# Five closing chunks split in dead columns of the last first-layer row, four kept in parts, and no chunks kept early in z

### Which function is being tuned?

```python
h = relu(adj @ (x @ W1) + b1)          # x: 8192 x 128
h = relu(adj @ (h @ W2) + b2)
x = layernorm(x + h)                   # over the 128 columns
```

### What does the change do?

Five chunks of the closing (the first of rows 0, 1, 5, 9 and 13) are loaded and split while the last first-layer row runs, into columns of `z` and `y` that are dead by then; their native form goes. The last four chunks of row 15 are split into dead columns of `z` when the first layer uses them, and stay there: the closing neither loads nor splits them again, and the native form of the one goes. Ten closing rows keep a native first chunk. The 40 chunks kept in `z` early are kept no more: each is loaded again when it is needed. Chunks that have such a place take no slot of the rings.

```diff
+AHEAD = [Ahead(0, "z", 0, 1), Ahead(1, "z", 2, 3), Ahead(5, "y", 0, 3), Ahead(9, "y", 4, 7), Ahead(13, "y", 8, 11)]
+KEPT = {(0, 0): ("z", 4), (0, 1): ("z", 6), (1, 0): ("z", 8), (1, 1): ("z", 10)}
+BEHIND = 14
...
-                    if kind == LAYER1 and kb // GROUP == phase and kb % GROUP < columns_kept(phase, blocks):
-                        place = ("z", half, kept_column(j, kb % GROUP, blocks))
-                    if kind == AGAIN and q == phase - 1 and kb % GROUP < columns_kept(q, blocks):
-                        place = ("z again", half, kept_column(j, kb % GROUP, blocks))
+                    if r == blocks - 1 and kind == LAYER1:
+                        home = KEPT[kb - (blocks - GROUP), half]
...
-            native = i == 0
-            place = ("y", 0, r) if native and r % HALF == 0 else None
+            home = {(a.row, 0): (a.where, a.column) for a in AHEAD}.get((r, i))
+            if r == blocks - 1:
+                home = KEPT[i // CHUNKS, i % CHUNKS]
...
+            n = self.last_of_column[a.freed_by] + BEHIND
...
+            self.ahead_at[n] = a
...
+            def load_ahead(a):
+                sp.wait_ge(a_used, plan.last_of_column[a.freed_by] + 1)
+                home = (a.where, a.column)
+                sp.dma_start(raw_at_home(home), a_t[a.row * in_dram + CHUNKS * (blocks - GROUP), :, :, :])\
+                    .then_inc(home_in[home], 16)
...
+            def round_ahead(a):
+                home = (a.where, a.column)
+                act.wait_ge(home_in[home], 16)
+                nc.scalar.copy(hi_at_home(home), raw_at_home(home)).then_inc(a_hi_made, 1)
...
-                if i > 0:
+                if plan.at[w, i] in plan.made:
                     round_chunk(plan.at[w, i])
...
-                        nc.tensor.matmul(total(s), lo_of[:, c.kb, k], a_hi[:, split[n] % HI, t, :],
+                        nc.tensor.matmul(total(s), lo_of[:, c.kb, k], hi(n)[:, t, :],
```

More of the change, by code:

```diff
@@ L26 @@
 LAYER1, FUSED, AGAIN, CLOSE = "layer1", "fused", "again", "close"
-Chunk = namedtuple("Chunk", "kind row kb half sums place native")
+Chunk = namedtuple("Chunk", "kind row kb half sums home native")
+Ahead = namedtuple("Ahead", "row where column freed_by")
+AHEAD = [Ahead(0, "z", 0, 1), Ahead(1, "z", 2, 3), Ahead(5, "y", 0, 3), Ahead(9, "y", 4, 7), Ahead(13, "y", 8, 11)]
+KEPT = {(0, 0): ("z", 4), (0, 1): ("z", 6), (1, 0): ("z", 8), (1, 1): ("z", 10)}
+BEHIND = 14
 def row_plan(phase, blocks):
@@ L50, in row_plan @@
     return plan + single[-2:]
[L53 to L59, removed]
 class Plan:
@@ L75, in __init__ @@
                 for half in range(CHUNKS):
-                    place = None
-                    if kind == LAYER1 and kb // GROUP == phase and kb % GROUP < columns_kept(phase, blocks):
-                        place = ("z", half, kept_column(j, kb % GROUP, blocks))
-                    if kind == AGAIN and q == phase - 1 and kb % GROUP < columns_kept(q, blocks):
-                        place = ("z again", half, kept_column(j, kb % GROUP, blocks))
-                    self.chunks.append(Chunk(kind, of, kb, half, sums, place, r == 0 and kb == 0))
+                    home = None
+                    if r == blocks - 1 and kind == LAYER1:
+                        home = KEPT[kb - (blocks - GROUP), half]
+                    self.chunks.append(Chunk(kind, of, kb, half, sums, home, r == 0 and kb == 0))
         self.closing = len(self.chunks)
@@ L93, in __init__ @@
         for r, i in self.order:
-            native = i == 0
-            place = ("y", 0, r) if native and r % HALF == 0 else None
+            home = {(a.row, 0): (a.where, a.column) for a in AHEAD}.get((r, i))
+            if r == blocks - 1:
+                home = KEPT[i // CHUNKS, i % CHUNKS]
             self.at[r, i] = len(self.chunks)
-            self.chunks.append(Chunk(CLOSE, r, blocks - GROUP + i // CHUNKS, i % CHUNKS, [("close", r)], place,
-                                     native))
+            self.chunks.append(Chunk(CLOSE, r, blocks - GROUP + i // CHUNKS, i % CHUNKS, [("close", r)], home,
+                                     i == 0 and home is None))
         self.first, self.last = {}, {}
@@ L118, in __init__ @@
             seen.add(s[-1])
-        self.split, self.loads = [], {}
-        self.kept_places = sorted({c.place for c in self.chunks if c.place and c.place[0] == "z"})
-        loaded = {}
-        for n, c in enumerate(self.chunks):
[L124 to L136, removed]
+        self.last_of_column = {c.kb: n for n, c in enumerate(self.chunks) if ("one", blocks - 1) in c.sums}
+        self.ahead_at = {}
+        for a in AHEAD:
+            n = self.last_of_column[a.freed_by] + BEHIND
+            while n in self.ahead_at:
+                n += 1
+            assert self.row_begins[-2] < n < self.closing
+            self.ahead_at[n] = a
+        self.slot, self.slot_users, self.ring, self.ring_users = {}, [], {}, []
+        self.made, self.made_ahead, split = {}, {}, 0
+        for n, c in enumerate(self.chunks):
+            if n in self.ahead_at:
+                split += 1
+                self.made_ahead[self.ahead_at[n].row] = split
+            if c.kind == CLOSE and c.home:
+                continue
+            if not c.home:
+                self.slot[n] = len(self.slot_users)
+                self.slot_users.append(n)
+            if c.native:
+                continue
+            if not c.home:
+                self.ring[n] = len(self.ring_users)
+                self.ring_users.append(n)
+            split += 1
+            self.made[n] = split
 def gnn_kernel(nc, a_t, x_t, w1, b1, w2, b2, ident, out):
@@ L141, in gnn_kernel @@
     plan = Plan(blocks)
-    chunks, split = plan.chunks, plan.split
+    chunks = plan.chunks
     in_dram = blocks * CHUNKS
@@ L166, in gnn_kernel @@
         size = blocks * BLOCK * mybir.dt.size(F32)
-        y_place = nc.alloc_sbuf_tensor_at("y_place", [P, blocks, BLOCK], F32, offset=base_of_y)
+        y_hi_place = nc.alloc_sbuf_tensor_at("y_hi_place", [P, blocks, BLOCK], F32, offset=base_of_y)
         x_again = nc.alloc_sbuf_tensor_at("x_again", [P, blocks, BLOCK], F32, offset=base_of_y + size)
-        z_place = [nc.alloc_sbuf_tensor_at(f"z_place{h}", [P, blocks, BLOCK], F32, offset=base_of_y + (2 + h) * size)
-                   for h in range(CHUNKS)]
+        z_lo_place = nc.alloc_sbuf_tensor_at("z_lo_place", [P, blocks, BLOCK], F32, offset=base_of_y + 3 * size)
         base_of_raw = base_of_y + 4 * size
@@ L198, in gnn_kernel @@
         a_in = [sem(f"a_in{s}") for s in range(RAW)]
-        kept_in = {place: sem(f"kept_in{place[1]}_{place[2]}") for place in plan.kept_places}
-        early_in = [sem(f"early_in{i}") for i in range(blocks // HALF)]
+        home_in = {home: sem("home_in_%s%d" % home) for home in
+                   [(a.where, a.column) for a in AHEAD] + list(KEPT.values())}
         a_hi_made, a_lo_made, a_used = sem("a_hi_made"), sem("a_lo_made"), sem("a_used")
@@ L210, in gnn_kernel, with raw, hi, lo @@
         stored = sem("stored")
-        def landed(n):
[L213 to L231, removed]
+        def raw(n):
+            return raw_at_home(chunks[n].home) if chunks[n].home else a_raw[:, plan.slot[n] % RAW, :, :]
+        def hi(n):
+            return hi_at_home(chunks[n].home) if chunks[n].home else a_hi[:, plan.ring[n] % HI, :, :]
+        def lo(n):
+            return lo_at_home(chunks[n].home) if chunks[n].home else a_lo[:, plan.slot[n] % RAW, :, :]
+        def raw_at_home(home):
+            where, c = home
+            return z_lo_place[:, c:c + HALF, :] if where == "z" else y_hi_place[:, c + HALF:c + 2 * HALF, :]
+        def hi_at_home(home):
+            where, c = home
+            return (z_hi if where == "z" else y_hi)[:, c:c + HALF, :]
+        def lo_at_home(home):
+            where, c = home
+            return z_lo[:, c:c + HALF, :] if where == "z" else y_hi[:, c + HALF:c + 2 * HALF, :]
+        def landed(n):
+            return home_in[chunks[n].home] if chunks[n].home else a_in[plan.slot[n] % RAW]
+        def landings(n):
+            return 16 if chunks[n].home else 16 * (plan.slot[n] // RAW + 1)
         def bank_of_y(kb, t):
@@ L255, in load, with load_x_again @@
                 c = chunks[n]
[L256 to L261, removed]
+                if c.home:
+                    sp.wait_ge(a_used, plan.last_of_column[c.home[1] + HALF - 1] + 1)
+                elif plan.slot[n] >= RAW:
+                    sp.wait_ge(a_used, plan.slot_users[plan.slot[n] - RAW] + 1)
                 sp.dma_start(raw(n), a_t[c.row * in_dram + CHUNKS * c.kb + c.half, :, :, :])\
                     .then_inc(landed(n), 16)
-            def load_early(column):
+            def load_x_again(column):
                 sp.wait_ge(a_used, plan.last_of_column[column] + 1)
@@ L285, in _ @@
                 while early and n > plan.last_of_column[early[0]] + RAW:
-                    load_early(early.pop(0))
```

(36 more changed lines are left out.)

### Where does the old version spend its time?

How to read it: one execution, slowest core, us unless ns; L and a number is a source line. 1 busy time by engine, 2 the same in 40 slices (tenths; PEclk the granted TensorE clock), 3 DMA queues, 4 the chain that set the end, 5 groups by cost and what they waited for, 6 DMA issues and landing times.

```text
span 1452.2 us, 16752 instructions
## 1 busy us (share of the span) xinstructions
PE 1441.9 (99%) x6438; PEld 1185.3 (82%) x6438; DVE 1050.4 (72%) x1030; ACT 870.7 (60%) x914; POOL 0.2 (0%) x4
## 2 busy tenths in 40 slices
PE   9999999999999999999999999999999999999998
PEld 7888888888888888888888888888888888888775
DVE  6888877777777776767667667667667667666887
ACT  5777766666565655555555555555555446545786
POOL 0000000000000000000000000000000000000000
PEclk9999999999999999999999999999999999999999
DMA  9998897879787887868878878868878788989996
GB/s 377 348 379 291 295 343 261 307 269 322 230 307 234 295 275 254 288 223 292 277 249 278 269 247 281 266 230 277 266 234 275 242 259 284 316 311 333 328 336 212
DMA packets 117150, 412.35 MB, mean 284 GB/s; under 512 B 13264, under 2 KB 13648, under 8 KB 117072
## 3 DMA queue, kind: packets, MB, share of 16 engines
q1 hardware_dynamic: 116928, 411.23, 82.5%
q10 hardware_dynamic: 144, 0.07, 0.0%
HBM read 407.05 MB, written 4.19 MB: 283 GB/s over the span
## 4 chain that ended last, share of the span: by engine, by line
PE 99%; DVE 0%; DMA 0%; ACT 0%; issue 0%; ACTq 0%
PE one L533 16%; PE one L535 16%; PE one L537 16%; PE again L537 8%; PE again L533 8%; PE again L535 8%; PE two L537 7%; PE two L535 7%; PE two L533 7%; PE again L529 2%; PE small L555 1%; PE small L544 1%; PE one L564 0%; DMA w_sb<-w 0%; PE one L529 0%; DVE a_lo L393 0%
## 5 line engine op out<-in xcount | busy, mean ns | idle before, releaser
L393 DVE TENSOR_TENSOR a_lo<-a_raw,a_hi 128x1024 fp32r<-128x1024 f32 x704 | 856.3, 1223 | 331.3 <-ACT a_hi L310 294.1
L310 ACT CAST a_hi<-a_raw 128x1024 fp32r<-128x1024 f32 x704 | 736.4, 1050 | 484.3 <-PE two L537 347.8
L533 PE MATMUL one<-a_hi,y_lo 128*128 128x512 f32 x1020 | 399.4, 392 | 1.3 <-DVE a_lo L393 1.3
L535 PE MATMUL one<-a_hi,y_hi 128*128 128x512 f32 x1020 | 397.0, 389 | 0.0
L537 PE MATMUL one<-a_lo,y_hi 128*128 128x512 f32 x1020 | 396.9, 389 | 0.0
L533 PEld LDWEIGHTS one<-a_hi,y_lo 128*128 128x128 f32 x1020 | 191.6, 188 | 40.7 <-issue 2.1
L537 PEld LDWEIGHTS one<-a_lo,y_hi 128*128 128x128 f32 x1020 | 191.5, 188 | 39.7
L535 PEld LDWEIGHTS one<-a_hi,y_hi 128*128 128x128 f32 x1020 | 191.6, 188 | 38.7
L533 PE MATMUL again<-a_hi,z_lo 128*128 128x512 f32 x544 | 219.3, 403 | 0.1
L537 PE MATMUL again<-a_lo,z_hi 128*128 128x512 f32 x544 | 212.0, 390 | 0.0
L535 PE MATMUL again<-a_hi,z_hi 128*128 128x512 f32 x544 | 211.8, 389 | 0.0
(11 more groups left out here) (46 smaller groups left out, 319.9 us busy)
## 6 DMA issues: line engine op xcount, KB each, us to landing
a_raw<-a_t SPq DMA_DIRECT2D x712, 512.0 KB, 5.0
z_place<-a_t SPq DMA_DIRECT2D x40, 512.0 KB, 5.0
side<-x_t SPq DMA_DIRECT2D x16, 256.0 KB, 7.9
x_again<-x_t SPq DMA_DIRECT2D x16, 256.0 KB, 5.3
y_place<-a_t SPq DMA_DIRECT2D x8, 512.0 KB, 6.0
out<-side SPq DMA_DIRECT2D x16, 256.0 KB, 5.6
w_sb<-w ACTq DMA_DIRECT2D x1, 64.0 KB, 3.4
w_sb<-w SPq DMA_DIRECT2D x1, 64.0 KB, 4.1
```

The costliest lines, as they stand in the source:

```text
L310: nc.scalar.copy(hi(n), raw(n)).then_inc(a_hi_made, 1)
L393: nc.vector.tensor_tensor(lo(n), raw(n), hi(n), ALU.subtract).then_inc(a_lo_made, 1)
L533: nc.tensor.matmul(total(s), lo_of[:, c.kb, k], a_hi[:, split[n] % HI, t, :], start=begins, stop=False, skip_group_check=goes_on)
L535: nc.tensor.matmul(total(s), hi_of[:, c.kb, k], a_hi[:, split[n] % HI, t, :], start=False, stop=False, skip_group_check=goes_on)
```

### How long did it take before?

| | before |
| --- | --- |
| time, median of 3 runs (lowest to highest) | 1453.94 us (1453.62 to 1454.6) |
| the profiled execution's own time | 1453.96 us |
| its span in the trace | 1452.2 us |
| TensorE (PE) busy | 1441.9 us (99%), 6438 matmul records |
| VectorE (DVE), ScalarE (ACT) busy | 1050.4 us (72%), 870.7 us (60%) |
| waits of PE in the trace, all | 1.3, 1.0, 0.8 and 0.7 us |
| chain that ended last | PE 99% |
| DMA | 412.35 MB, mean 284 GB/s |
| chunk loads of 512 KB | 712 to `a_raw`, 40 to `z_place`, 8 to `y_place` |

### What was predicted before the run?

The prediction took TensorE to bound the kernel everywhere, the closing included. From 1453.9 us it took 2.1 us for six native chunks and added nothing for loads, splits or tail: 1451.8 us, range 1450.9 to 1453.6.

### What happened to the run time?

Change in run time: -0.17%.

After the change the kernel takes 1451.36 us, the median of 20 runs (1450.75 to 1452.48); before, run beside it, 1454.07 us (1453.08 to 1454.78). The ratio is 0.9983, its 95% interval 0.9977 to 0.9989: 2.7 us less, faster, but by less than 0.2%. The span of the profiled execution is 1449.4 us, 2.8 us less than before's 1452.2.

What follows compares the result with a forecast made beforehand.

Steps and rivals of the forecast that it cites:

- TensorE bounds the whole kernel, so only its own work counts: Whole kernel, closing included: TensorE busy 99% of the span, waits under 4 us; only its work or late loads move the end.
- A native chunk costs 1.71 us and a split one 1.36, so six save 2.1 us: Closing, TensorE: six of sixteen native chunks go, each that becomes split saving 0.35 us, together 2.1 us.
- The splits moved to the last row, and the loads and splits spared in row 15, are free: Last row: ScalarE and VectorE have room for five chunks' splits; row 15: TensorE doesn't wait for the work saved.
- Forty loads more cause no stall: Mostly rows 2 to 7: 40 loads of 512 KB, third-row DMA share from 0.84 to about 0.95, no stall.
- The rival of two rows held up at 306 GB/s, about 1460 us: Third and fourth rows load-bound, 62 us each instead of 55, losing some 14 us less ring's lead; slower: 0.09.
- The tail is unchanged, and the sum is 1451.8 us: Behind the last matmul: no change; whole kernel: 1453.9 - 2.1 = 1451.8 us.

### Why was the prediction right?

The main cause of the measured 2.7 us: six of the closing's sixteen native chunks became split chunks, each 0.36 us shorter on TensorE, which is the engine that sets the time there. (The closing sums the last four chunks of every row. A native chunk is read as it was loaded, by two float32 matmuls; a split one was first parted into a rounded part and a rest, and takes six float32r matmuls.) The closing, from its first matmul to its last transposes, went from 102.47 to 100.31 us, 2.16 us. The proof is the kernel before with nothing changed but these six chunks, split in the closing itself: 1452.19 us beside 1454.24 before, and a closing of 100.28 us. In all seven kernels that were profiled the closing goes by the number of its native chunks alone: 100.28 to 100.31 us with ten, 100.64 with eleven, 102.14 with fifteen, 102.47 and 102.49 with sixteen.

*TensorE bounds the whole kernel, so only its own work counts.* Right. It waits four times in the whole span, about 4 us together, before and after and in all five other kernels that were run. The places that the change prepares are not what it gains from: with the five chunks split in the closing instead of ahead the kernel took 1451.52 us, and 1451.36 with them split ahead.

*A native chunk costs 1.71 us and a split one 1.36, so six save 2.1 us.* Right, and it holds chunk by chunk. With the five native again the closing was 1.83 us longer, 0.366 each; with only row 15's first chunk native again it was 0.33 us longer. The native chunk is two float32 matmuls, and the trace shows them as four records. The Trainium skill, FP8 and Floating Point Precision, section TensorE Precision Notes, has a reason why native is not cheaper: true float32 takes four passes through the array. Counted so, the two matmuls are eight passes where the split chunk has six matmuls, and 1.71 us is 0.21 us a pass. The trace's times fit that, but its records do not show passes.

*The splits moved to the last row, and the loads and splits spared in row 15, are free.* Right as far as it went: with row 15's four chunks loaded and split again the kernel lost 0.33 us in the closing, which is its one native chunk, and the stretch behind the last transposes stayed 6.75 us. In the last 92.4 us before the closing VectorE is busy 62.6 us after the change, 57.7 before: there was room. What the prediction did not ask is whether the splits had to move at all. They had not, for these six.

*Forty loads more cause no stall.* Right: they are 36 net, the DMA share from 142 to 196 us rose from 0.84 to 0.94 (0.95 was forecast), and no wait of TensorE came with it: from the first split matmul to the closing it is 1329.26 us before and 1329.31 after. The places given up alone left the time at 1453.78 us beside 1454.01 (ratio 0.999 to 1.0007). The rival of two rows held up at 306 GB/s, about 1460 us, fell because that was the rate that was asked for, and not a limit: with more to load the same stretch moved 343 GB/s. The prediction calls this stretch the third row; it is the end of the third and the start of the fourth. Its second row, from 44 to 90 us, is half the first. The sums do not hang on that.

*The tail is unchanged, and the sum is 1451.8 us.* The sum came out, 0.4 us over the measured 1451.36, but the tail did not stay: the prediction put its change at nothing without a reason. In the two profiled executions 0.6 us lie outside the closing's matmuls. Behind the start of the last transposes it is 6.75 us for 7.09, and in the seven kernels profiled this goes with the 40 chunks kept early in `z`: 7.09 in both that keep them (the kernel before, and that with six chunks split in place), 6.75 or 6.76 in the five that do not, among them the kernel before with nothing but the early places given up. So some 0.34 us seem to belong to the change, to its dropped places; this rests on one profile of each kernel, and the times alone are too scattered to show it. In the trace's records it lies behind the last store, between SyncE's last branch and the drain that follows: 0.42 us from start to start where early chunks are kept, 0.16 to 0.17 elsewhere, and the drain itself 0.08 us for 0.01. What sets that was not tried.

The other 0.25 us, by which the closing begins earlier, I do not put down to the change. They arise before the first split matmul of the kernel, at 13.36 us before and 13.06 after; the kernel with six chunks split in place, whose opening is that of before, has it at 12.32. Executions of one kernel spread over 1.7 us besides.

The Trainium skill, Perfetto Trace Analysis, section Identifying the Most-Contended Engine, warns that matmul busy time is a poor measure of how near a kernel is to its roofline (the best that the engine could do). This case bears it out: PE is 99% busy before and after, and where time was to be gained shows in the starts of the matmuls.

### What carries over to other kernels?

Where one engine works without a gap, price a change by the pitch of that engine's own instructions, from start to start in the timeline and across the joint to the next kind, and multiply: for the closing it held here to a tenth of a microsecond (2.1 us forecast, 2.16 read). Then look at both ends of the kernel too: 0.34 us seem to have gone there that no sum had. Before building places and early loads to make room on a helper engine, try the plain form: with VectorE busy 18.9 of 20 us TensorE still did not wait. (Its parts go into rings of slots ahead of TensorE; how much of that lead is needed was not tried.) A high DMA share was no limit here: at 0.94 to 0.97 the queue of loads still spent 84.1 of 110 us, from 90 to 200 us, waiting for TensorE to free slots. Look at what the queue waits for.

### What did the runs show of the hardware that was not expected?

A float32r matmul of 512 columns starts 0.227 us after the one before it (six take 1.36 us), and a native chunk, counted as eight passes as above, takes 0.214 us a pass (eight take 1.71 us), at the same granted clock of 1.00, the level of 2.4 GHz. At the native pace, by this estimate, six would take 1.28 us, and the change would have saved 2.6 us instead of 2.16. What the 0.013 us are spent on was not tried.

DMA moved 360 GB/s at a share of 0.97 from 90 to 142 us after the change, and 385 GB/s at 0.99 in 20 us of the closing (1380 to 1400 us) with five chunks split there, without a wait of TensorE.
